# Two head pairs at a time in a three-stream attention stage

### What is the reference?

```python
sim = (q @ k.T + einsum(q, rel_k[dist])) * SCALE          # text
attn = softmax(sim)
out = attn @ v + einsum(attn, rel_v[dist])
out = out + stream(Wk_ip, Wv_ip, ctx_i) * (tanh(alpha) + 1)   # softmax of its own
out = out + stream(Wk_ap, Wv_ap, ctx_a) * (tanh(beta) + 1)    # softmax of its own
return out.reshape(b, nq, 1024) @ Wo + bo
```

### What was edited?

A step becomes a unit of two pairs. TensorE does the scores of both, then the values of two pairs (n-4 and n-3), then the first piece, the transposes of pair n-2, the second piece, the transposes of pair n-1, and what pieces are left. The lists of VectorE and ScalarE follow the same units, and the table of pieces is redistributed over four units of a group. The read of `rel_d` back from memory now waits for the sums by distance of the group before.

```diff
@@ -2029,8 +2029,9 @@
 PAIRS = 2 * TILES
 LAST = GROUPS * PAIRS
 
-FILLS = {0: [("Q", 0)], 1: [("Q", 1), ("E", 0)], 2: [("K", 0)], 3: [("K", 1), ("RS", 0)], 4: [("V", 0)],
-         5: [("V", 1), ("RV", 0)], 6: [("Y", 0), ("X", 0)], 7: [("Y", 1), ("X", 1)]}
+UNITS = PAIRS // 2
+FILLS = {0: [("Q", 0), ("Q", 1)], 1: [("E", 0), ("K", 0), ("K", 1), ("X", 0)],
+         2: [("RS", 0), ("V", 0), ("V", 1), ("X", 1)], 3: [("RV", 0), ("Y", 0), ("Y", 1)]}
 FILL_PER = {"Q": 2, "E": 1, "K": 2, "RS": 1, "RV": 1, "V": 2, "Y": 2}
 
 
...
@@ -2192,6 +2193,8 @@
                     sp.wait_ge(relp_ready, q.count(16, 4 * g + 4))
                     sp.dma_start(skewed(by_dist_p), rel_p[:]).then_inc(prob_out, 16)
                     sp.wait_ge(prob_out, q.count(64, 16 * g + 32))
+                    if not (first and g == 0):
+                        sp.wait_ge(rs_ready, q.count(4, g))
                     sp.dma_start(rel_d[:], by_dist_p).then_inc(prob_in, 16)
                 if g == 2 and not last:
                     sp.wait_ge(in_bank["V"], q.count(8, 8))
@@ -2324,25 +2327,32 @@
                                     ALU.add).then_inc(taken["Y"], 1)
 
             def steps(q, g, first, last):
-                for p in range(PAIRS):
-                    n = PAIRS * g + p
-                    mine = [(k, w, c) for k, (w, c) in enumerate(fills_due(g, p, first, last))
+                for u in range(UNITS):
+                    n = PAIRS * g + 2 * u
+                    mine = [(k, w, c) for k, (w, c) in enumerate(fills_due(g, u, first, last))
                             if w in ("E", "K", "RV", "Y")]
-                    if 0 <= n < LAST:
+                    now = 0 <= n < LAST
+                    if now:
                         maxima(q, n)
+                        maxima(q, n + 1)
                     for k, w, c in mine:
                         if k == 0:
                             evict(q, g, w, c, first)
-                    if g >= 0 and there(n - 1, first, last):
-                        scaled(q, n - 1, first)
+                    if now:
+                        scaled(q, n, first)
                     for k, w, c in mine:
-                        if k > 0:
+                        if k == 1:
                             evict(q, g, w, c, first)
-                    if p == 2 and not (first and g <= 0):
+                    if now:
+                        scaled(q, n + 1, first)
+                    if u == 1 and not (first and g <= 0):
                         by_distance(q, g - 1)
-                    if (g, p) == (1, 4) and not last:
+                    for k, w, c in mine:
+                        if k > 1:
+                            evict(q, g, w, c, first)
+                    if (g, u) == (1, 2) and not last:
                         nm.moments(nc, dve, G, q.count(1, 1))
-                    if (g, p) == (2, 1) and not last:
+                    if (g, u) == (2, 0) and not last:
                         dve.wait_ge(in_bank["X"], q.count(2, 2))
                         nm.normalised(nc, dve, G, q.count(1, 1))
 
@@ -2403,23 +2413,32 @@
                 nc.scalar.copy(o, ps[:, OB].rearrange("p (t c q) -> p t c q", t=2, c=GC)).then_inc(o_taken, 1)
 
             def steps(q, g, first, last):
-                for p in range(PAIRS):
-                    n = PAIRS * g + p
-                    mine = [(k, w, c) for k, (w, c) in enumerate(fills_due(g, p, first, last))
+                for u in range(UNITS):
+                    n = PAIRS * g + 2 * u
+                    mine = [(k, w, c) for k, (w, c) in enumerate(fills_due(g, u, first, last))
                             if w not in ("E", "K", "RV", "Y")]
-                    if p % 4 == 3 and g >= 0 and there(n - 4, first, last):
-                        heads_out(q, (n - 4) // 4, first)
+                    now, before = 0 <= n < LAST, g >= 0 and there(n - 2, first, last)
+                    if now:
+                        exps(q, n, first)
+                    if u % 2 == 1 and g >= 0 and there(n - 3, first, last):
+                        heads_out(q, (n - 3) // 4, first)
                     for k, w, c in mine:
                         if k == 0:
                             evict(q, g, w, c, first)
-                    if g >= 0 and there(n - 2, first, last):
+                    if before:
                         turned(q, n - 2, 0, first)
                         turned(q, n - 2, 1, first)
+                    if now:
+                        exps(q, n + 1, first)
                     for k, w, c in mine:
-                        if k > 0:
+                        if k == 1:
                             evict(q, g, w, c, first)
-                    if 0 <= n < LAST:
-                        exps(q, n, first)
+                    if before:
+                        turned(q, n - 1, 0, first)
+                        turned(q, n - 1, 1, first)
+                    for k, w, c in mine:
+                        if k > 1:
+                            evict(q, g, w, c, first)
 
             over_groups(steps)
 
...
@@ -2530,22 +2549,31 @@
                 i.then_inc(pv_done, 1)
 
             def steps(q, g, first, last):
-                for p in range(PAIRS):
-                    n = PAIRS * g + p
-                    due = fills_due(g, p, first, last)
+                for u in range(UNITS):
+                    n = PAIRS * g + 2 * u
+                    due = fills_due(g, u, first, last)
+                    before = g >= 0 and there(n - 2, first, last)
                     if 0 <= n < LAST:
                         scores(q, n, first)
+                        scores(q, n + 1, first)
+                    if g >= 0 and there(n - 4, first, last):
+                        values(q, n - 4, first)
+                        values(q, n - 3, first)
                     for k, (w, c) in enumerate(due):
                         if k == 0:
-                            fill(q, g, p, k, w, c, first, last)
-                    if g >= 0 and there(n - 2, first, last):
+                            fill(q, g, u, k, w, c, first, last)
+                    if before:
                         turn(q, n - 2, 0, first)
                         turn(q, n - 2, 1, first)
-                    if g >= 0 and there(n - 3, first, last):
-                        values(q, n - 3, first)
                     for k, (w, c) in enumerate(due):
-                        if k > 0:
-                            fill(q, g, p, k, w, c, first, last)
+                        if k == 1:
+                            fill(q, g, u, k, w, c, first, last)
+                    if before:
+                        turn(q, n - 1, 0, first)
+                        turn(q, n - 1, 1, first)
+                    for k, (w, c) in enumerate(due):
+                        if k > 1:
+                            fill(q, g, u, k, w, c, first, last)
 
             over_groups(steps)
 
```

More of the change, by code:

```diff
@@ L2039, in fill_shift, with fills_due @@
     return -1 if what in ("RS", "RV", "Y") else 1
-def fills_due(g, p, first, last):
-    out = [("X", 0), ("X", 1)] if (g, p) == (-1, 0) else []
-    for what, c in FILLS[p]:
+def fills_due(g, u, first, last):
+    out = [("X", 0), ("X", 1)] if (g, u) == (-1, 0) else []
+    for what, c in FILLS[u]:
         if what == "X":
@@ L2062, in fill_number, with fill_before @@
     return q.count(GROUPS * k, k * (g + fill_shift(what)) + c + 1)
-def fill_before(g, p, slot, first, last):
-    due = fills_due(g, p, first, last)
+def fill_before(g, u, slot, first, last):
+    due = fills_due(g, u, first, last)
     if slot > 0:
@@ L2070, in fill_before @@
     while True:
-        g, p = (g, p - 1) if p else (g - 1, PAIRS - 1)
-        if g < -1 or (g == -1 and p < 0):
+        g, u = (g, u - 1) if u else (g - 1, UNITS - 1)
+        if g < -1:
             return None
-        due = fills_due(g if first or g >= 0 else GROUPS - 1, p, first, last and g >= 0)
+        due = fills_due(g if first or g >= 0 else GROUPS - 1, u, first, last and g >= 0)
         if due:
@@ L2430, in _, with fill @@
             pe.wait_ge(set_up, 4)
-            def fill(q, g, p, slot, what, c, first, last):
+            def fill(q, g, u, slot, what, c, first, last):
                 gd = g + fill_shift(what)
@@ L2435, in fill @@
                 w0 = gd % GROUPS * GH * DIMH
-                before = fill_before(g, p, slot, first, last)
+                before = fill_before(g, u, slot, first, last)
                 if before:
```

### What did one profiled run look like?

One profiled execution on the slowest core, in us unless ns is written; L12 is line 12 of the kernel. 1 busy time (PEld: TensorE's weight loads), 2 busy tenths in 40 slices (PEclk: granted clock), 3 DMA queues, 4 the chain that ended last, 5 costly groups with the idle time before them and its releaser, 6 DMA issues. The chain is left out here.

```text
span 5020.2 us, 68134 instructions
## 1 busy us (share of the span) xinstructions
PE 4446.9 (89%) x23970; PEld 2427.7 (48%) x23970; DVE 3204.5 (64%) x7640; ACT 2447.9 (49%) x5507; POOL 895.9 (18%) x560
## 2 busy tenths in 40 slices
PE   5999959999779997677757699999999999899998
PEld 2333323434223332224534466666666666555555
DVE  4777737777557775776867566666677667443433
ACT  2666626666536665222123267677767777211111
POOL 2332044452132220331124300000000000000000
PEclk8999969999889998667978899999999999999999
DMA  7455235535055651000020010010111000100001
GB/s 128 65 73 78 39 54 72 69 54 68 25 80 78 84 73 26 0 0 30 17 85 0 15 33 29 29 33 26 31 33 33 26 31 24 56 0 0 0 0 34
DMA packets 182087, 204.70 MB, mean 41 GB/s; under 512 B 43689, under 2 KB 164521, under 8 KB 180018
## 3 DMA queue, kind: packets, MB, share of 16 engines
q1 hardware_dynamic: 181810, 201.10, 22.5%
HBM read 140.28 MB, written 60.78 MB: 40 GB/s over the span
## 5 line engine op out<-in xcount | busy, mean ns | idle before, releaser
L2387 ACT ACTIVATE L3x_pexp<-L3x_ps,L3x_nmax 128x77 f32<-128x77 f32 (+2 forms) x1536 | 600.3, 433 | 0.0
L2269 DVE TENSOR_REDUCE L3x_nmax<-L3x_ps 128x2 f32<-128x154 f32 (+2 forms) x768 | 346.2, 506 | 240.3 <-PE L3x_ps L2500 237.9
L436 DVE TENSOR_REDUCE L1x_maxes<-L1x_ps_max 128x1 f32<-128x512 f32 x512 | 328.5, 684 | 121.7 <-PE L1x_ps_max L691 120.5
L436 DVE TENSOR_REDUCE L0x_maxes<-L0x_ps_max 128x1 f32<-128x512 f32 x512 | 328.3, 684 | 121.5 <-PE L0x_ps_max L691 120.2
L2395 ACT COPY L3x_pT<-L3x_ps 128x512 f32<-128x512 f32 x512 | 275.0, 593 | 226.6 <-PE L3x_ps L2508 226.2
L436 DVE TENSOR_REDUCE L0f_maxes<-L0f_ps_max 128x1 f32<-128x512 f32 x512 | 328.9, 684 | 73.2 <-PE L0f_ps_max L691 71.5
L2285 DVE TENSOR_SCALAR L3x_pexp<-L3x_pexp,L3x_rsum 128x77 f32<-128x77 f32 (+2 forms) x1536 | 357.6, 305 | 6.8
L2387 ACT ACTIVATION_READ_ACCUMULATOR L3x_pexp<-L3x_ps,L3x_nmax 128x1 f32 x1536 | 360.3, 235 | 0.0
L1908 ACT ACTIVATE L3f_act_g<-L3f_ps_gu 128x512 f32<-128x512 f32 x128 | 76.4, 597 | 564.8 <-PE L3f_ps_gu L1953 564.8
L613 ACT ACTIVATE L0f_probs<-L0f_ps_sc 128x1024 f32<-128x1024 f32 x256 | 259.2, 1025 | 170.2 <-PE L0f_ps_sc L680 168.4
L1852 DVE TENSOR_TENSOR L3f_h<-L3f_act_g,L3f_ps_gu 128x512 f32<-128x512 f32 x128 | 88.0, 687 | 386.7 <-ACT L3f_act_g L1908 385.5
(11 more groups left out here) (455 smaller groups left out, 8830.7 us busy)
## 6 DMA issues: line engine op xcount, KB each, us to landing
rel_scratch<-L3x_rel_e SPq DMA_DIRECT2D x32, 408.0 KB, 2.4
L3x_rel_d<-prob_scratch SPq DMA_DIRECT2D x32, 408.0 KB, 3.1
L0x_kstack<-parts_scratch SPq DMA_DIRECT2D x48, 256.0 KB, 9.0
L0x_qstack<-parts_scratch SPq DMA_DIRECT2D x48, 256.0 KB, 9.5
L0f_kstack<-parts_scratch SPq DMA_DIRECT2D x48, 256.0 KB, 9.1
L0f_qstack<-parts_scratch SPq DMA_DIRECT2D x48, 256.0 KB, 9.2
L1x_kstack<-parts_scratch SPq DMA_DIRECT2D x48, 256.0 KB, 9.1
L1x_qstack<-parts_scratch SPq DMA_DIRECT2D x48, 256.0 KB, 9.4
```

What stands on the lines that cost most here:

```text
L436: V.tensor_reduce(maxes[:, t, head:head + 1], ps_max[:, unit % 2, :], AX.X, ALU.max).then_inc(max_taken, 1)
L2269: i = V.tensor_reduce(nmax[:, n % 4, s], ps[:, bank:bank + 2, a:b], AX.X, ALU.max, negate=True)
L2387: i = nc.scalar.activation(pexp[:, n % 4, e, a:b], ps[:, SB + 2 * (n % 2) + e, a:b], ACT.Exp, bias=nmax[:, n % 4, s, e:e + 1], accum_out=s ...
```

### How fast was the old version?

| | before |
|---|---|
| time, median of 3 runs | 5023.1 us (5016.35 to 5032.33) |
| the profiled execution's own time | 5022.0 us |
| its span | 5020.2 us |
| TensorE (PE) busy | 4446.9 us (89%) |
| VectorE (DVE) busy | 3204.5 us (64%) |
| ScalarE (ACT) busy | 2447.9 us (49%) |
| in 3600 to 3800 us, in the touched stage: PE, DVE, ACT busy | 199.66, 139.44, 139.47 us |
| the same stretch: granted TensorE clock | 1.00 |

### Did it help?

The kernel now needs 0.68% more time.

| | before | after |
|---|---|---|
| time, median of 4 runs | 5020.08 us | 5055.84 us |
| ratio, 95% interval | | 1.0068 [1.0049, 1.0086] |
| span of the profiled execution | 5020.2 us | 5054.1 us |
| touched stage, from the start of the first E piece to that of the last Y piece | 1416.9 us | 1450.7 us |

What follows compares the result with a forecast made beforehand. TensorE's own sequence in the last attention stage was taken as the bound: 45 us less change-over, 42 us more waits, and 1 to 2 us for each of seven X and normalisation cases, gave 5025 us, between 4988 and 5055.

Steps and rivals of the forecast that it cites:

- gain and loss nearly cancel: Last attention stage: 45 us saved in change-overs against 42 us of added waits; 5025 us expected, within 0.3% given chance 0.36.
- The bottleneck: Last attention stage: TensorE sets the pace, busy 199.66 of 200 us at clock 1.00; VectorE and ScalarE about 139 us each.
- The gain in change-overs: TensorE, like blocks side by side: about 27 change-overs in place of 32 and three, 1.4 us less per group of eight pairs.
- the scores of two heads run side by side on halves of the array: TensorE scores: two passes deep, at most 0.91 us of 1.06, so at least 0.1 to 0.15 us is change-over.
- The waits of the ordinary group: Small pieces in a unit's first slot, behind two maxima on VectorE: late evictions add 1.3 us a group, 42 us.
- E late by 0.7 and RS by 0.6: Shared bank: E leaves about 0.7 us after TensorE wants it for K, RS about 0.6 us late for V.
- the forecast 0.1: Ordinary group of eight pairs: the net of 1.4 us saved in change-overs and 1.3 us added in waits.
- X and the normalisation: Seven times in all, following another piece with no block between: perhaps 1 to 2 us more each.
- 45 us less and 42 us more: Last attention stage, 32 groups: change-overs save 45 us in all, late evictions of E and RS cost 42 us.

### Why was the prediction partly right and partly wrong?

**What set the result.** The forecast was that gain and loss nearly cancel, at 5025 us and 5055 at most; 5055.84 was measured. The touched stage has 32 groups of eight pairs of heads, and between the pairs TensorE does small pieces (Q, K, V, E, RS, RV, Y, X) that share one PSUM bank, each waiting until the one before it is evicted. The kernel lost 33.9 us in this stage, and 27.6 us of them in the seven groups in which the next sequence is normalised and its two X pieces are turned. With the normalisation moved one unit earlier and X put between scores and values, these groups fell from 48.1 to 50.6 us to 44.65 and the kernel to 1.0013 of the time before. That is the main cause, shown by undoing it: in the new order the normalisation stands on VectorE directly ahead of the maxima behind which E is evicted, and X stands directly behind K and V in the bank that all pieces share.

**The bottleneck was read rightly.** TensorE sets the pace of the stage (busy 199.66 of 200 us before), and the differences are its blocks, its waits and its clock.

**The gain in change-overs was there, and larger.** The forecast was 1.4 us less per group of eight pairs. Measured: scores 1.92 us for two pairs where each took 1.06 alone, values 1.89 where each took 1.02, and transposes ahead of a Q piece 0.88 where they took 0.97 ahead of values. With the scores and the values of two pairs taken alternately again, the stage grew by 21.6 us. That the scores of two heads run side by side on halves of the array, which the forecast used, is what the Trainium skill says in "TensorE: Matmul & The Clock Gate", section "The mechanism" of its part on packing: matmuls at different tile positions run at the same time. The trace agrees: two heads' scores start the next block after 1.06 us, while a Q piece of as many records and columns needs 1.82.

**The waits of the ordinary group were there too, and also larger.** The forecast was 1.3 us a group, E late by 0.7 and RS by 0.6. Transposes that wait for nothing take 0.88 us to the next piece. In an ordinary group after the change they take 1.84 and 1.22 us ahead of the two K pieces, 1.22 and 1.10 ahead of the two V pieces: 0.96 + 0.34 + 0.34 + 0.22 = 1.9 us more. E was late by somewhat more than forecast, RS by less, and K's own eviction was not in the sum. As the group became 0.30 us shorter in all (43.83 to 43.53), the saving without these waits was 2.2 us. The net of 0.3 us a group came near the forecast 0.1 partly by luck: gain and waits were both put 0.6 to 0.8 us too low. Moving E's eviction alone between the two maxima does not win the wait back: the stage became 7.0 us longer, and the wait went to K.

**The step that failed: X and the normalisation, "perhaps 1 to 2 us each".** That is 7 to 14 us in all; with 45 us less and 42 us more, the forecast's own terms come to 4 to 11 us more time, of which its 5025 us took 2. Measured, the seven groups lost 27.6 us against before, 3.9 us each. The waits for which the forecast gave its reason, X with no block in front of it, are 1.05 to 1.21 and 0.78 us, some 13 us in seven groups. Missing was what the normalisation does: it stands ahead of the maxima on VectorE, so TensorE waits 2.09 us for E where it waits 0.8 elsewhere, 9 us in seven groups, and after that wait the granted clock was 0.50 in four of the seven, which costs 5.7 us. With the normalisation one unit earlier the wait was 0.79 again, the clock stayed at 1.00, and the stage became 13.8 us shorter; with X moved alone it became 10.2 us shorter. In the Trainium skill, "TensorE: Matmul & The Clock Gate", section "Loop structure matters more than you think", the clock is a matter of the loop: matmuls back to back keep it up, and a long wait between them lets it fall. The granted clock here agrees in four of the seven groups (in one of them 0.91 in the stretch with the 2.09 us wait and 0.50 in the next); in the three others the clock stayed at 1.00 behind the same wait.

**What was not in the sum: both ends of the stage, 12.8 us.** The first two stretches lost 9.4 us and the end 3.4. At the start there are no RS, RV and Y pieces and at first no values, and at the end no Q, K and V, so less stands between blocks that wait for another engine. The timeline of PE after shows the long waits, at the start and at the end:

```profile
2896.97 1.98 PE L2465 MATMUL L3x_ps<-L3x_xnT,streams_wq 128*128 128x512 f32 x4 [1.62 <-ACT L3x_qT L2374]
...
2905.22 3.17 PE L2476 MATMUL L3x_ps<-L3x_kv_in,streams_wk 128*128 128x77 f32 x12 [2.59 <-DVE L3x_rel_e L2310]
...
2925.74 1.97 PE L2545 MATMUL L3x_ps<-L3x_pT,L3x_v 128*64 128x128 f32 x32
2927.64 1.09 PE L2527 MATMUL L3x_ps<-ident,L3x_pexp 128*128 128x128 f32 x8
2930.74 1.77 PE L2527 MATMUL L3x_ps<-ident,L3x_pexp 128*128 128x128 f32 x8 [2.01 <-DVE L3x_pexp L2288]
```

```profile
4292.35 1.57 PE L2527 MATMUL L3x_ps<-ident,L3x_pexp 128*128 128x128 f32 x8 [2.64 <-ACT L3x_pT L2405]
...
4302.60 1.57 PE L2527 MATMUL L3x_ps<-ident,L3x_pexp 128*128 128x128 f32 x8 [2.44 <-ACT L3x_pT L2405]
```

A second Q piece waits for the eviction of the first, and E is late by 2.59 us. At the three other places two transposes stand side by side, and the second waits for the scaling of its pair or for the bank that ScalarE has still to empty. Behind the four waits of over 2 us the granted clock was 0.50. In the order of before, values and scores of other pairs stood between two transposes, the longest wait in the first group was 0.8 us, and the clock was 1.00 from 2876 to 4298 us. E's part is shown by a run: with E evicted between the two maxima its wait there was 0.97 us, the clock stayed at 1.00 from 2880 to 2950 us, and the first group took 43.03 in place of 45.66 us. That the larger unit causes the other waits at the ends is read from the traces; no run undid it there.

### What carries over to other kernels?

Putting like blocks of TensorE side by side saved change-overs here, but the list of every other engine must be walked through for the same unit, and not for the ordinary one alone: the rare pieces and the first and last rounds decide when the ordinary gain is 0.3 us in 43.8. Where pieces share one bank, a block that waits for nothing should stand between any two of them. A rare job on an engine that evicts belongs behind a unit whose next piece another engine evicts: here the normalisation moved ahead of a unit whose first piece, Q, is evicted by ScalarE.

### What did the hardware show?

The same wait of 2.09 us for E was followed by the lower clock in four of the seven groups and not in the other three (48.1 us each); with X moved alone it was followed by the lower clock in all seven. With scores and values in turn, a wait of 1.82 us was followed by it in four of seven. Waits of 0.79 and 1.20 us in the same groups were never followed by it: after the normalisation was moved, all seven took 46.8 us at a clock of 1.00. Scores, values, scores, values of two pairs cost 0.36 us more than the same four blocks sorted by kind (4.17 against 3.81 us).
